# Pool rounds the rotated rows by a second sum, with new orders of the engines' queues

**Profile.** One profiled execution on the slowest core, in us unless ns is written; L12 is line 12 of the kernel. 1 busy time (PEld: TensorE's weight loads), 2 busy tenths in 40 slices (PEclk: granted clock), 3 DMA queues, 4 the chain that ended last, 5 costly groups with the idle time before them and its releaser, 6 DMA issues.

```text
span 531.1 us, 13516 instructions
## 1 busy us (share of the span) xinstructions
PE 481.7 (91%) x4450; PEld 371.3 (70%) x4450; DVE 462.5 (87%) x1433; ACT 321.6 (61%) x704; POOL 325.2 (61%) x179
## 2 busy tenths in 40 slices
PE   1668999999999999999999999999999999989582
PEld 0446677777777877777777777787778777767461
DVE  5769689989989898999899998989899989989757
ACT  1357766768576666757675867666675767575010
POOL 2616858484929585685849492957668584910445
PEclk9999999999999999999999999999999999999785
DMA  6204526271626153452626162524435271605020
GB/s 190 80 0 128 112 99 136 90 151 62 156 64 159 44 149 83 128 114 87 145 89 148 44 170 62 148 54 143 89 121 121 79 153 79 149 8 130 20 80 1
DMA packets 25930, 54.00 MB, mean 102 GB/s; under 512 B 5936, under 2 KB 13360, under 8 KB 25904
## 3 DMA queue, kind: packets, MB, share of 16 engines
q1 hardware_dynamic: 25040, 52.45, 38.2%
q10 hardware_dynamic: 864, 1.22, 0.7%
HBM read 4.36 MB, written 1.05 MB: 10 GB/s over the span
## 4 chain that ended last, share of the span: by engine, by line
PE 84%; ACT 4%; DVE 4%; POOL 4%; issue 3%; DMA 1%; SPq 0%; DVEq 0%; POOLq 0%; ACTq 0%
PE s_ps L1044 24%; PE o_ps L1089 14%; PE ring_ps L1057 13%; PE o_ps L1071 11%; PE ring_ps L1105 6%; PE ring_ps L1025 5%; PE ring_ps L1016 5%; PE ring_ps L1018 3%; PE ring_ps L1017 3%; ACT v L646 1%; POOL qk L548 1%; PE s_ps L977 1%; ACT xnT L627 1%; PE s_ps L971 1%; DMA y<-in_x 1%
## 5 line engine op out<-in xcount | busy, mean ns | idle before, releaser
L665 ACT ACTIVATE p_head<-p_head,neg_max 128x256 f32<-128x256 f32 (+7 forms) x256 | 196.2, 768 | 84.8 <-DVE neg_max L817 83.7
L817 DVE CUSTOM_DVE_ANT_0 p_head<-s_ps,mask 128x128 f32<-128x128 f32 (+7 forms) x256 | 186.5, 753 | 3.3 <-issue 2.6
L548 POOL TENSOR_TENSOR qk<-qk,cos_s 128x1024 f32<-128x1024 f32 x30 | 71.6, 2388 | 110.9 <-DMA qk_swap<-qk 110.9
L825 DVE COPY pt<-ring_ps 128x512 f32<-128x512 f32 (+2 forms) x176 | 103.4, 610 | 8.5 <-PE ring_ps L1057 6.7
L1057 PE MATMUL ring_ps<-ident,p_head 128*128 128x128 f32 x672 | 91.5, 277 | 4.4 <-ACT v L646 2.0
L557 POOL TENSOR_TENSOR qk_lo<-qk,qk_hi 128x1024 fp32r<-128x1024 f32 x30 | 71.4, 2380 | 34.8 <-ACT qk_hi L655 34.8
L1044 PE MATMUL s_ps<-qk_hi 64*128 64x512 f32 (+2 forms) x384 | 79.6, 409 | 13.3 <-DVE neg_max L817 8.5
L845 DVE SCALAR_TENSOR_TENSOR y<-ring_ps,inv_sum,y 128x128 f32<-128x128 f32 x256 | 72.0, 344 | 21.7 <-PE ring_ps L1105 20.6
L1057 PEld LDWEIGHTS ring_ps<-ident,p_head 128*128 128x128 f32 x672 | 74.6, 141 | 18.9 <-issue 5.8
L1089 PE MATMUL o_ps<-pt,v 128*64 128x256 f32 (+3 forms) x640 | 79.5, 395 | 0.4 <-DVE pt L825 0.4
L552 POOL TENSOR_TENSOR qk<-qk,qk_swap 128x1024 f32<-128x1024 f32 x30 | 71.0, 2368 | 2.4
(11 more groups left out here) (100 smaller groups left out, 552.9 us busy)
## 6 DMA issues: line engine op xcount, KB each, us to landing
regrouped<-by_block SPq DMA_DIRECT2D x256, 120.0 KB, 2.3
qk_swap<-qk SPq DMA_DIRECT2D x64, 256.0 KB, 2.4
y<-in_x SPq DMA_DIRECT2D x4, 256.0 KB, 7.1
w_qk<-in_qkv_wT SPq DMA_DIRECT2D x8, 128.0 KB, 2.1
out_y<-y SPq DMA_DIRECT2D x1, 1024.0 KB, 5.1
cos_s<-in_cos ACTq DMA_DIRECT2D x1, 512.0 KB, 4.5
sin_s<-in_sin ACTq DMA_DIRECT2D x1, 512.0 KB, 5.7
w_v<-in_qkv_wT SPq DMA_DIRECT2D x8, 64.0 KB, 1.9
```

The costliest lines, as they stand in the source:

```text
L548: pool.tensor_tensor(dst[:, hf, :, :], dst[:, hf, :, :], rotary(tab, hf), ALU.mult).then_inc(rope_part, 1)
L665: nc.scalar.activation(rows, rows, ACT.Exp, scale=-1.0, bias=neg_max[:, n:n + 1], accum_out=row_sum[:, b % 2, c, h, j:j + 1]).then_inc(pro ...
L817: nc.vector.tensor_tensor_reduce(probs[c][h][:, p_off(c, j):p_off(c, j) + w], s_bank(c, j, h)[:, 0:w], mask[:, 8 * P - w:8 * P], -1.0, 3.4 ...
L825: nc.vector.tensor_copy(out_rows, in_rows).then_inc(pt_dve[c], 1)
```

**Timings so far.**

| what | before |
|---|---|
| time, median of 3 runs | 533.09 us (533.04 to 534.91) |
| the profiled execution: time, span | 532.92 us, 531.1 us |
| PE busy, share of the span | 481.7 us, 91% |
| DVE busy | 462.5 us, 87% |
| ACT busy | 321.6 us, 61% |
| POOL busy | 325.2 us, 61% |
| POOL idle ahead of the first product (L548), for the swap | 110.9 us in 15 waits |
| POOL idle ahead of the remainder (L557), for ScalarE's rounding | 34.8 us in 15 waits |
| PE busy from 0 to 40 us, 200 to 400 us, 500 to 531 us | 17.65, 198.31, 18.69 us |

**Reference program.**

```python
x = L0_attn_x                                   # 2 batches x 1024 rows x 128
qkv = einsum('btd,ed->bte', layernorm(x), qkv_w)  # 16 heads of 64
q, k, v = heads(qkv)
q = q * cos + rotate_half(q) * sin              # the rotation
k = k * cos + rotate_half(k) * sin
scores = einsum('bhqd,bhkd->bhqk', q, k) * 64 ** -0.5
attn = softmax(where(causal, scores, -inf))
x = x + einsum('bte,de->btd', merge(einsum('bhqk,bhkd->bhqd', attn, v)), out_w)
x = x + ffn(layernorm(x))   # top 2 of 8 experts; an expert over its capacity is dropped whole
```

**Change tried.** Pool writes `qk_hi` itself: it does the sum of the two products once with an fp32r output, once more in fp32, and then the remainder, one half of the rows after the other. ScalarE rounds only the first step's rows, which VectorE rotates. The orders of TensorE, VectorE, ScalarE and the transfers are new; five of the copies of turned probabilities are ScalarE's now instead of one. TensorE gets matmuls whose results nobody reads (`unread`) ahead of and in its first frame.

```diff
--- before.py
+++ after.py
@@ -52,23 +52,22 @@
 SWAPS = 2
 
 PE_ORDER = items("""
-    J0+ J1+ T101- T020 J2+ S12 J3+ T010 P10- P12- P14- S11 V0 V1 T000 T031 T021 T030 S10 Y0- P00 P02
-    S01+ S00+ T111 T112 T100 T110 T102 S02+ Y1- S03+ Q12 Q13 S13+
+    J1+ J0+ T102- T112- T100- S12 J2+ J3+ T021 P10- P12- P14- S10 V0 V1 T020 T030 T031 T010 T000 S11
+    Y1- P00 P02 S02+ S01+ T111 T110 T101 S00+ S03+ Y0 Q13 Q12 S13+
 """)
 
 DVE_ORDER = items("""
-    S000+ S001+ T111 S011+ T100 T102 S010+ Y10- S021+ T110 S031+ S030+ S020+ Y11- S130+ S131+ T101
-    T020+ Q130+ S121+ S120+ Q131+ Q121+ Q120+ T010+ S110+ T000+ S111+ T021+ T031+ T030+ S100+ S101+
-    Y00 Y01
+    Y10- Y11- S021+ S011+ S020+ S010+ T111 S000+ S030+ S001+ S031+ Y00 Y01 S131+ S130+ T102 T112
+    Q131+ S120+ S121+ Q130+ Q120+ Q121+ S100+ S101+ T020+ T010+ T031+ T000+ S111+ S110+
 """)
 
 ACT_ORDER = items("""
-    J0+ J1+ S130 J2+ S131 J3+ S001 S121 S120 V0 V1 P1- H0+ S111 S101 S110 S100 T112 S010+ P0 H1+
-    S011+ S021+ S020+ S031+ S030+ S000+
+    S020 J1+ J0+ S131 S130 T100- S001 J2+ S120 S121 J3+ S010 P1- T021 S000 V0 V1 T030 S101 H0+ S110
+    S111 P0 T101 H1+ S100 T110 S021+ S030+ S011+ S031+
 """)
 
 SP_ORDER = items("""
-    W0+ W1+ A0 X00 A1- X01 X02 X03 A2
+    W0+ W1+ A0 X00 A1- X01 X02 A2 X03
 """)
 
 
@@ -154,11 +153,11 @@
     return out
 
 
-PE_EXTRA = {"first": placed("S03+: XT2 XT3", "S13+: XD0"), "over": placed("Y1-: GT0 GT1 GL0 GT2 GL1")}
+PE_EXTRA = {"first": placed("S00+: UO2", "S03+: UO1 XT2 XT3 UR6", "S13+: UR5 XD0"), "over": placed("Y1-: GT0 GT1 GL0 GT2 GL1")}
 PE_LAST = [i for i in PE_ORDER if i[0] != "Q" or i[1]]
-PE_OVER = items("T101- Y0- Q12- Q13- P10- P12- P14- Y1-")
-ACT_EXTRA = {"first": placed("S010+: XC2 XC3"), "over": placed("P1-: GC0 GC1 GC2")}
-DVE_EXTRA = {"first": placed("S021+: XR1", "S031+: XQ1", "S020+: XL2 XL3"), "last": placed("Y11-: GN0", "Y01: GN1")}
+PE_OVER = items("T102- T112- T100- Q13- Q12- P10- P12- P14- Y1-")
+ACT_EXTRA = {"first": placed("S021+: XC2 XC3"), "over": placed("P1-: GC0 GC1 GC2")}
+DVE_EXTRA = {"first": placed("S000+: XR1", "S030+: XQ1", "S031+: XL2 XL3"), "last": placed("Y11-: GN0", "Y01: GN1")}
 DVE_OVER = items("Y10- Y11-")
 
 
@@ -547,27 +546,24 @@
                 def times(dst, tab, hf):
                     pool.tensor_tensor(dst[:, hf, :, :], dst[:, hf, :, :], rotary(tab, hf), ALU.mult).then_inc(rope_part, 1)
 
-                def add(hf):
+                def split(hf):
                     pool.wait_ge(rope_part, at(4, p, b, 2 * hf + 2))
+                    if hf == 0:
+                        await_step(pool, scores_ready[1], 4, p, b - 2, 4)
+                    pool.tensor_tensor(qk_hi[:, b % 2, hf, :, :], qk[:, hf, :, :], qk_swap[:, hf, :, :],
+                                       ALU.add).then_inc(rope_hi, 1)
+                    pool.wait_ge(rope_hi, at(2, p, b, hf + 1))
                     pool.tensor_tensor(qk[:, hf, :, :], qk[:, hf, :, :], qk_swap[:, hf, :, :],
                                        ALU.add).then_inc(rope_sum, 1)
-
-                def rest(hf):
-                    pool.wait_ge(rope_hi, at(2, p, b, hf + 1))
+                    pool.wait_ge(rope_sum, at(2, p, b, hf + 1))
                     pool.tensor_tensor(qk_lo[:, b % 2, hf, :, :], qk[:, hf, :, :], qk_hi[:, b % 2, hf, :, :],
                                        ALU.subtract).then_inc(rope_ready, 1)
 
-                pool.wait_ge(swapped[0], 16 * at(SWAPS, p, b, SWAPS))
-                times(qk, cos_s, 0)
-                times(qk_swap, sin_s, 0)
-                add(0)
-                pool.wait_ge(swapped[1], 16 * at(SWAPS, p, b, SWAPS))
-                times(qk, cos_s, 1)
-                await_step(pool, scores_ready[1], 4, p, b - 2, 4)
-                rest(0)
-                times(qk_swap, sin_s, 1)
-                add(1)
-                rest(1)
+                for hf in range(2):
+                    pool.wait_ge(swapped[hf], 16 * at(SWAPS, p, b, SWAPS))
+                    times(qk, cos_s, hf)
+                    times(qk_swap, sin_s, hf)
+                    split(hf)
 
             def split_weights(p):
 
@@ -648,11 +644,9 @@
 
             def rounded(p, b, hf):
 
-                rows = rows_0 if isinstance(p, int) and 2 * p + b == 0 else qk
-                if hf == 0:
-                    await_step(act, scores_ready[1], 4, p, b - 2, 4)
-                act.wait_ge(rope_sum, at(2, p, b, hf + 1))
-                nc.scalar.activation(qk_hi[:, b % 2, hf, :, :], rows[:, hf, :, :], ACT.Copy).then_inc(rope_hi, 1)
+                if isinstance(p, int) and 2 * p + b == 0:
+                    act.wait_ge(rope_sum, hf + 1)
+                    nc.scalar.activation(qk_hi[:, 0, hf, :, :], rows_0[:, hf, :, :], ACT.Copy).then_inc(rope_hi, 1)
 
             def exps(p, b, c, j, h):
                 w = KEY_BLOCKS[c, j] * P
@@ -971,6 +965,11 @@
                     mm = nc.tensor.transpose(bank_of_g[:, t * P:(t + 1) * P], xn_at[again][:, 4 * g + t, :], ident[:, :])
                 mm.then_inc(xn_turned, 1)
 
+            def unread(count, out_bank):
+                for _ in range(count):
+                    nc.tensor.matmul(out_bank, ident[:, :], y[:, 0:2, :].rearrange("p t d -> p (t d)"), start=True,
+                                     stop=True)
+
             def gate_logits(part):
                 pe.wait_ge(xnT_ready, 4 + PARTS[part].stop // 4)
                 for n, t in enumerate(range(PARTS[part].start, PARTS[part].stop)):
@@ -1131,6 +1130,10 @@
                     if item[2] == 3:
                         pe.wait_ge(qkv_ready, 4)
                     turn_xn(item[2], (o_ps[:, :], ring_ps[:, 0, :])[item[2] - 2], False)
+                elif item[0] == "UO":
+                    unread(item[2], o_ps[:, 0:256])
+                elif item[0] == "UR":
+                    unread(item[2], ring_ps[:, 1, 0:256])
                 elif item[0] == "XD":
 
                     pe.wait_ge(xn_split, 4)
@@ -1156,9 +1159,12 @@
             for x in sorted(range(2), key=lambda x: J_RANK[x,]):
                 fill(x)
             turn_xn(1, s_ps[:, 0, 512:1024], False)
+            pe.wait_ge(load_x[0], 16)
+            unread(4, o_ps[:, 0:256])
             pe.wait_ge(xn_split, 2)
             for x in sorted(range(2, 4), key=lambda x: J_RANK[x,]):
                 fill(x)
+            unread(7, o_ps[:, 0:256])
             pe.wait_ge(load_gate, 16)
             pe.wait_ge(const_ready, 2)
             run(pe, PE_ORDER, step, PE_EXTRA, PE_LAST, PE_OVER)
```

**Estimate beforehand.** TensorE's work bounds the kernel before (frame 28.92 us); after, the loop through Pool's rotation does, at 31.0 us. 533.1 + 32 - 5 (3 head, 2 end) = 560 us, range 550 to 567.

**Effect.** The edit cost 7.5% of the run time.

The kernel after took 574.44 us (570.15 to 576.96), the kernel before 533.55 us: a ratio of 1.0754, with a 95% interval from 1.0676 to 1.0831. The direction was forecast, the size not: 574.4 us lies above the range of 550 to 567 us. The profiled execution took 572.5 us, with a span of 570.7 us against 531.1.

The account below looks back on a forecast made before the run.

Parts of the forecast that it names:

- The loop: From projections over swap and Pool's rotation to S13: 31.0 us, 2.1 over the frame, +32 us over fifteen steps.
- The head: Ahead of the first frame: unread matmuls fill TensorE's idle gaps, where matmuls ran slower; 3 us off.
- The end: At the kernel's end: a shorter end, 2 us off the time.
- The way to the other side: Second sum hidden by earlier swap or fp32r sum much under 2.38 us: frame stays 28.9 us, 528 us; faster 0.06.

**Why the forecast of slower was right and its size too small.**

**Main cause.** Pool's second sum makes the loop of projections, copy, swap, rotation and S13 longer than TensorE's work: ten operations on Pool in place of eight make the loop 31.1 us where TensorE's step took 28.8. Put alone into the kernel before, Pool's new rotation, without ScalarE's rounding, took it from 534.0 to 576.6 us; with the old rotation and the rounding put back into the kernel after, with the new orders and the unread matmuls kept, it took 526.5 us. So the orders and the unread matmuls together gain 1.4%, and the sum costs some 43 us without them and 48 us with them.

**The steps that failed.** Two terms of the sum were wrong. It took each wait of TensorE ahead of S13 to cost only its length and put nothing for the clock behind it, which cost 6.6 us; and it took 3 us off the head for the unread matmuls, where the head became 1.0 us longer.

**The loop: right, slightly too small.** The prediction read in the trace of the kernel before that Pool ended 0.5 us ahead of S13, that S13 is the last item of the frame and the next projections stand behind it, and it put the new loop at 31.0 us against a frame of 28.92. Ten of the 14 intervals between rotations measured 31.07 to 31.20 us, and a rotation 24.07 us where 24.0 was put. The other parts of the loop, read in one step, are as forecast: 5.36 us from the projections to Pool's first product, 0.06 us from Pool's end to S13, 1.59 us from there to the projections. The excess per step is 31.12 - 28.79 = 2.33 us rather than 2.1, in part as the unhindered step is 28.79 us on average; with the last rotation, 2.4 us longer, it makes 35.0 us where 32 were put.

**The wait's effect on the clock: left out.** In the profiled execution the granted clock fell behind four of these waits: behind one of 2.71 us it went from 1.00 to 0.50, and the matmuls of 512 columns from 0.39 to 0.63 us. As the projections behind S13 lie on the loop, these four steps took 32.60 to 33.11 us. That is 6.6 us in this execution. With three unread matmuls put into each wait no step was longer than 31.23 us, and the kernel took 565.7 us instead of 574.4. This is the largest term that the prediction lacked. 565.7 us lies within its range, but above 560 still, as the loop's and the head's misses stay. The four runs of the kernel after order by their mean granted clock: 570.2 us at 0.969, 572.5 at 0.963, 576.4 at 0.952, 577.0 at 0.949.

The Trainium skill, "TensorE: Matmul & The Clock Gate", section "HAM oscillation — how this bites in real kernels", tells of a kernel whose matmuls wait for a transfer in every tile and start each tile throttled. This trace agrees in part: with Pool in the place of the transfer, the clock fell behind 4 of the 15 waits ahead of S13 and stayed up behind the other 11.

**The head: the wrong way.** 3 us were taken off for the unread matmuls. With them the first S13 lasted 1.59 us up to the next matmul where it had lasted 2.86 (its first matmul 0.51 us instead of 0.80), a gain of 1.27 us; but it began 0.36 us later, and five unread matmuls, from 38.27 to 40.35 us, stand between it and the second step's projections. These began 1.17 us later, and Pool's first product came at 45.78 us, 1.0 us later than before. Faster matmuls ahead of a wait are worth what the last item gains, less what was put in front of it. The swap ahead of that product was issued at 41.64, 41.88 and 42.04 us in three executions of kernels without unread matmuls, and at 41.24, 42.72 and 42.81 us in three with them. The early one of these, with the second sum taken out, is the one whose clock came up earlier: 0.90 from 30 to 32 us, against 0.50 in the kernel after. So their own worth varies with when the clock comes up, and the most that these rows show in their favour is 0.80 us, not 3.

**The end: right in direction.** 2 us were put for a shorter end, without naming what shortens it; from the last S13 to the end it took 58.37 us instead of 61.48. It goes with the new orders: with the second sum taken out and the new orders kept it is 58.54 us, and with the second sum put into the old orders 62.06. (It was 60.50 in the execution without unread matmuls, where the clock fell behind that S13.)

**The way to the other side did not occur.** The prediction named an earlier swap or an fp32r sum well under 2.38 us; the fp32r sum took 2.37 us on average, the fp32 sum 2.38, and the swap still landed after 2.4 us.

Of the miss in the profiled execution, 12.5 us, the loop has 3.0 us, the clock 6.6, the head 4.0, and the end -1.1.

**What to carry to other kernels.**

An engine that is busy 61% of the time, as Pool was, can be 0.5 us from setting the pace: follow the loop from an item round to the same item one step later, over every engine and transfer, and compare its length with the busiest engine's work. When a change makes TensorE wait once in a step, add what the clock may lose behind the wait, here 1.5 to 2.0 us in four steps of 14, above all where the next matmuls lie on the same loop. Where such a wait can't be avoided, work for TensorE inside it can be free, as three unread matmuls in each wait were here, while the same work in front of an item of the loop is paid for, as with the five at the head (2.1 us).

**What the runs showed of the hardware.**

In the kernel after, TensorE's waits for Pool of nearly equal length ended either way. Behind the waits of 2.64 us (ended at 69.98 us), 2.38 (196.09), 2.71 (353.17) and 2.66 us (479.20) the clock fell; behind 2.64 (102.73), 2.67 (164.98) and 2.70 us (512.33) it did not. So the wait's length alone doesn't tell it in this trace. The time of this kernel spreads by 1.2% where the kernel before spreads by 0.4%.

The fall also comes late: behind these four waits, four to six of the six matmul pairs of S13 still take 0.39 to 0.46 us (a first one 0.50), near what they take at the high level, and the projections bear the cost.

Pool takes 2.37 us for a sum of 128x1024 that writes fp32r and 2.38 us for one that writes fp32. Its remainder takes 2.35 us on average; VectorE took 1.23 us for the same operation (the first step's remainder), though 2.86 us in one of six executions. The Trainium skill, "GPSIMD Engine Reference", section "3.1 Elementwise — side-by-side cycle accounting", gives 1.96 as the ratio of the two engines for an add of two fp32 inputs. For the remainder here it is 2.35 / 1.23 = 1.91, so the trace agrees.
